# Second attention layer: the load of the next tile to be normalised is issued ahead of the store of the finished one

**Profiler page.** One profiled execution on the slowest core, in us unless ns is written; L12 is line 12 of the kernel. 1 busy time (PEld: TensorE's weight loads), 2 busy tenths in 40 slices (PEclk: granted clock), 3 DMA queues, 4 the chain that ended last, 5 costly groups with the idle time before them and its releaser, 6 DMA issues.

```text
span 1856.0 us, 31367 instructions; the slowest of 8 cores (1832.1 to 1856.0 us)
## 1 busy us (share of the span) xinstructions
PE 1625.3 (88%) x11044; PEld 933.5 (50%) x11044; DVE 1195.6 (64%) x2119; ACT 1005.1 (54%) x1360; POOL 230.8 (12%) x244
## 2 busy tenths in 40 slices
PE   2497877765899999999988888988879999999998
PEld 2265555543454445444456655665644545454544
DVE  4276787777767677776734545445657676767773
ACT  3386777764554545454545555555535455454543
POOL 1001000000221111111101110101111121111110
PEclk9698988887999999999999989999989999999999
DMA  9997475554067101011030111110310101010100
GB/s 172 253 303 240 147 205 174 190 182 144 6 111 140 46 24 46 35 35 46 24 105 2 69 69 70 69 69 35 127 58 23 46 24 46 24 46 24 46 23 24
DMA packets 57992, 163.33 MB, mean 88 GB/s; under 512 B 5856, under 2 KB 6112, under 8 KB 57840
## 3 DMA queue, kind: packets, MB, share of 16 engines
q1 hardware_dynamic: 46064, 132.49, 21.7%
q0 software_dynamic: 11776, 28.84, 7.8%
HBM read 147.16 MB, written 31.46 MB: 96 GB/s over the span
## 4 chain that ended last, share of the span: by engine, by line
PE 66%; DVE 12%; DMA 9%; issue 6%; ACT 4%; SPq 1%; POOL 1%; DVEq 0%; ACTq 0%; POOLq 0%
PE pb L664 24%; PE pb L651 22%; PE pb L719 3%; DMA warena<-wr_t 3%; PE pbf L760 2%; DMA xt<-r_hbm 2%; PE pbf L640 2%; PE pb L760 1%; PE pbf L778 1%; DMA r_hbm<-xt 1%; PE pb L640 1%; DMA stage<-w_t 1%; PE pb L553 1%; PE pb L778 1%; DVE sa L1320 1%
## 5 line engine op out<-in xcount | busy, mean ns | idle before, releaser
L651 PE MATMUL pb<-w,xqT 128*128 128x512 fp8e4 x2048 | 473.1, 382 | 7.3 <-DVE hbuf L1480 4.4
L664 PE MATMUL pb<-w,hqT 128*128 128x512 fp8e4 x2048 | 452.0, 379 | 0.0
L664 PEld LDWEIGHTS pb<-w,hqT 128*128 128x128 bf16 x2048 | 199.1, 98 | 234.3
L651 PEld LDWEIGHTS pb<-w,xqT 128*128 128x128 bf16 x2048 | 196.6, 99 | 224.6 <-issue 15.1
L1061 ACT ACTIVATE hbuf<-hbuf 128x1024 f32<-128x1024 f32 x128 | 134.5, 1051 | 144.8 <-DVE hbuf L1480 141.3
L1055 ACT ACTIVATE hqT<-pb,cst 128x1024 bf16<-128x1024 f16 x64 | 71.3, 1114 | 174.1 <-PE pb L640 174.1
L1066 ACT ACTIVATE sqjunk<-hbuf 128x1024 bf16<-128x1024 f32 x128 | 135.0, 1055 | 9.7 <-ACT hbuf L1061 1.1
L1480 DVE SCALAR_TENSOR_TENSOR hbuf<-pb,warena 128x512 f32<-128x512 f32 x128 | 93.9, 747 | 65.5 <-PE pb L651 62.7
L1480 DVE SCALAR_TENSOR_TENSOR hbuf<-pb,fx,b1r 128x512 f32<-128x512 f32 x128 | 94.0, 747 | 65.4 <-PE pb L651 62.7
L719 PE MATMUL pb<-xnT,warena 128*128 128x256 bf16 x1024 | 131.5, 293 | 3.7 <-ACT kT L1121 3.4
L719 PEld LDWEIGHTS pb<-xnT,warena 128*128 128x128 bf16 x1024 | 105.9, 105 | 23.9 <-issue 5.0
(11 more groups left out here) (245 smaller groups left out, 2507.4 us busy)
## 6 DMA issues: line engine op xcount, KB each, us to landing
w<-w_t SPq DMA_DIRECT2D x32, 1024.0 KB, 16.3
xt<-r_hbm SPq DMA_DIRECT2D x53, 512.0 KB, 4.0
w<-w_t SPq DMA_DIRECT2D x34, 512.0 KB, 7.5
r_hbm<-xt SPq DMA_DIRECT2D x25, 512.0 KB, 2.6
stage<-w_t SPq DMA_DIRECT2D x22, 512.0 KB, 6.1
y<-xt SPq DMA_DIRECT2D x16, 512.0 KB, 2.9
r_hbm<-xt POOLq DMA_DIRECT2D x8, 512.0 KB, 6.9
xt<-x POOLq DMA_DIRECT2D x8, 512.0 KB, 9.5
```

The lines of the kernel that those rows point to most:

```text
L651: m = e.matmul(pb[cb % 4][:], xqT[:, 128 * ic:128 * ic + 128], W8[:, 4096 * cb + 512 * ic:4096 * cb + 512 * ic + 512], start=(ic == 0), st ...
L664: m = e.matmul(pb[4 + oh][:], hqT[:, 128 * hc:128 * hc + 128], W8[:, o:o + 512], start=(hc == 0), stop=(hc == 31))
```

**Old kernel.**

- time, median of 3 runs (lowest to highest): 1853.4 us (1851.38 to 1853.63)
- profiled execution, span of the slowest core (core 1): 1856.0 us
- spans of the 8 cores: 1832.1 to 1856.0 us
- the layer that is changed, 953 to 1363 us: 410 us, PE busy 352.66, DVE 210.17, ACT 220.56 us, granted clock 0.93, DMA share 0.20
- feed-forward after it, 1363 to 1856 us: 493 us, PE busy 481.12 us, granted clock 0.99
- feed-forward before it, 500 to 953 us: 453 us, PE busy 451.64 us, granted clock 1.00

**Computes.**

```python
x = x + _L0_attn_a_ref(_layernorm(x), ...)
x = x + _L0_ffn_ref(_layernorm(x), ...)
x = x + _L0_attn_b_ref(_layernorm(x), ...)
x = x + _L0_ffn_ref(_layernorm(x), ...)

def _L0_attn_b_ref(x, Wq, bq, Wk, bk, Wv, bv, Wo, bo, proj):
    Q, K, V = (heads(Wq, bq), heads(Wk, bk), heads(Wv, bv))
    qf = _phi(Q, proj)      # exp(u - sq) / sqrt(128) + 1e-6, 128 features a head
    kf = _phi(K, proj)
    ...
    kv = jnp.einsum('bhncm,bhncd->bhnmd', kf, vc)
    S_prev = jnp.cumsum(kv, axis=2) - kv
    inter_num = jnp.einsum('bhncm,bhnmd->bhncd', qf, S_prev)
    A = jnp.einsum('bhncm,bhnem->bhnce', qf, kf) * mask
    intra_num = jnp.einsum('bhnce,bhned->bhncd', A, vc)
    out = (inter_num + intra_num) / (inter_den + intra_den + EPS)[..., None]
    ...
    return out @ Wo.T + bo
```

**Change tried.** In each group SyncE issues the load of tile 2gg+4, to be normalised, first. Then it stores tile 2gg-1, loads the residual of tile 2gg+1, and loads tile 2gg+5, as before.

```diff
@@ -356,11 +356,12 @@
         load_resid(0)
         load_resid(1)
         for gg in range(8):
+            if gg < 6:
+                load_norm(2 * gg + 4)
             if gg:
                 store(2 * gg - 1)
                 load_resid(2 * gg + 1)
             if gg < 6:
-                load_norm(2 * gg + 4)
                 load_norm(2 * gg + 5)
             if gg == 6:
                 e.wait_ge(S["a_bln"], 16)
```

**Effect.** Faster: a run takes 1.8% less time than it did.

| | before | after |
|---|---|---|
| profiled execution, slowest core | 1856.0 us | 1819.3 us |
| spans of the 8 cores | 1832.1 to 1856.0 us | 1808.0 to 1819.3 us |
| ratio of the times, 95% interval | | 0.9824 [0.9805, 0.9842] |

The ratio is worth 1853.18 us x 0.0176 = 32.6 us (29.3 to 36.1), or 1820.6 us. (The plain median of the four times after, 1834.8 us, holds executions in which the cores of one die had a lower clock; the ratio leaves them out.) The time fell further than forecast: 1831 us had been predicted, and 1824 us as the lowest.

What follows compares the result with a forecast made beforehand. The prediction took a loop of waits through store and load in the second attention layer as the bound; five groups each saving 4.76 us less about 0.3 us gave 22.3 us, hence 1831 us, between 1824 and 1840 us.

Steps and rivals of the forecast that it cites:

- the loop of store, load and statistics: Second attention layer: VectorE's residual add, SyncE's store, landing, load, then statistics; VectorE idles 5.31 us in a typical group.
- a part of the wait would not be saved: Delayed groups of the second attention layer: the state update then waits for its matmul, 3.09 us in group 0.
- VectorE's cast of the state: Second attention layer: the cast takes 0.70 us in group 0, against 1.93 us in a delayed group.
- group 0 as the measure of a group without the wait: Second attention layer: group 0, no store ahead of its load, takes 46.46 us; a delayed group 51.22 us, 4.76 us more.
- the residual that group 0 hasn't got: Second attention layer: the residual ahead of the mask, absent in group 0, takes back about 0.3 us.
- The mis-sized term: Gain of the five groups of the second attention layer, from group 0's length: 5 x 4.46 = 22.3 us.
- the clock only as a risk: Denser TensorE gets a lower clock in this layer or the next feed-forward, kernel near 1858 us; chance of slower 0.02.

**Why the prediction had the way right and the size wrong.**

**Main cause.** In five groups of the second attention layer VectorE waited 28.3 us in all for the tile to be normalised, because SyncE loaded it only after the store ahead of it had landed. The change takes that wait to nothing, and the five groups went from 256.8 to 222.4 us: 34.4 us less, for 32.6 us (29.3 to 36.1) less in the kernel. More went than the wait itself. The runs price it group by group:

| group of | VectorE's wait | cast | 32 projection matmuls | granted clock | length |
|---|---|---|---|---|---|
| changed kernel | 0 | 0.70 us | 3.66 us | 1.00 | 44.48 us |
| load issued right behind the store, without waiting for its landing | 2.13 us | 1.92 us | 3.65 us | 1.00 | 45.38 us |
| kernel before, GpSimd's add moved off the cast | 5.29 us | 0.70 us | 3.65 us | 1.00 | 47.32 us |
| kernel before, TensorE kept at work in the wait | 5.31 us | 1.93 us | 3.65 us | 1.00 | 48.57 us |
| kernel before | 5.31 us | 1.93 us | 6.31 us | 0.93 | 51.22 us |

Row three against row one: a wait of 5.29 us with nothing else costs 2.84 us, so 2.45 us of it were free, time in which VectorE would have waited for TensorE anyhow. Row four against row three: the longer cast costs 1.25 us. Row five against row four: the clock costs 2.65 us. Together 2.84 + 1.25 + 2.65 = 6.74 us in this group. Row two wasn't used for these prices, and it fits them: 2.13 us of wait and 1.22 us of longer cast, less 2.45 us, are 0.90 us, the measured 45.38 - 44.48. Over the five groups of the slowest core before, the waits beyond the free part are 28.3 - 5 x 2.45 = 16 us, the casts 5 x 1.2 = 6 us, and what is left of the 34.4 us, some 12 us, is the clock. On the other seven cores the same sum leaves 5.7 to 9.6 us for it.

**Right: the loop of store, load and statistics, and that it would open.** The forecast said that the load would be issued about 14 us ahead of the store, and land before VectorE asks. In the trace after, it is issued at 1110.13 us and the store at 1124.99 us, and VectorE waits for no tile in the five groups. It also said that a part of the wait would not be saved, because the update of the state then waits for its matmul: it waits 2.04 us after, less than the 3.09 us that the forecast took from group 0.

**Right: the cast.** The forecast had seen that VectorE's cast of the state takes 1.93 us in a group with the wait and 0.70 us in one without, and 0.70 us it is after. The cause is GpSimd's add of the bias to the residual tile, which ran before from 1152.10 us, with the cast from 1152.86 us:

```profile
1152.10 2.13 POOL L451 TENSOR_TENSOR rx<-rx,xt 128x1024 f32<-128x1024 f32 x1
```

With this add moved away from it, and the wait kept, the cast took 0.70 us in all five groups. The Trainium skill, "SBUF — State Buffer", section "Who interferes with whom", says that VectorE's casts in a two-port mode and GpSimd share a pair of ports as an exclusive lock, the later one blocking until the earlier is done; the trace agrees, as the add ended at 1154.23 us and the cast about 0.56 us later, somewhat less than its own 0.70 us.

**Wrong: group 0 as the measure of a group without the wait.** The forecast took group 0, whose load has no store ahead, as the length that the other groups would come to: 46.46 us, and 0.3 us more for the residual that group 0 hasn't got. The others came to 44.48 us. That made the gain of each group 4.46 us, 22.3 us in all, where it was 6.9 us on average (34.4 / 5). Group 0 waits for no store, but ahead of it TensorE stands idle for 4.65 us, because there is no output of an earlier tile to project, and the matmuls that follow run at the lower clock: 12 scores in 1.44 us against 0.83 us, 32 projections in 4.77 us against 3.65 us. With 16 matmuls put into this idle time group 0 went from 46.58 to 44.01 us and its granted clock from 0.93 to 1.00. So the model group carried a loss of 2.6 us of its own, unlike the groups it stood for. Its clock before was 0.93, as in the group of 51.22 us, and so the difference of the two left what the clock costs out of the gain. The mis-sized term is worth 5 x (46.76 - 44.48) = 11.4 us; with the 22.3 us that is 33.7 us, and the last 0.7 us of the 34.4 us are the groups before that weren't 51.22 us long.

**Unseen: the clock on the credit side.** The forecast had the clock only as a risk, with a denser TensorE being granted less. The profile before already held a sign against that: the layer stood at 0.93 with TensorE's idle times in it, the denser feed-forward at 1.00. Behind idle times of 1.11 and 3.07 us, with 1.7 us of work between them, the 32 matmuls took 6.31 us, and with transposes repeated in the second of them 3.65 us. That is the step between the two levels, 1.2 and 2.4 GHz, in part of a group. It doesn't come every time: in a group of core 0 before, behind 0.92 and 3.07 us of idle time, the 32 matmuls took 3.65 us. What decides between the two is not shown here. The Trainium skill, "TensorE: Matmul & The Clock Gate", section "What's actually happening", says that the lower clock is the default and that activity releases it; the runs agree, as work in the idle time ahead of group 0 took its clock from 0.93 to 1.00. The feed-forward behind took 492.0 us before and after, so nothing was given back there.

**What to carry to other kernels.**

A stretch of the same kernel that is free of a wait is a good model for the others only if its clock is theirs too: compare the durations of the same matmuls in both before using its length. A wait that left TensorE idle for some microseconds was priced here as the wait less the slack behind it, plus whatever other engines' work it made longer on the chain, plus the slow matmuls that may follow; the last differs from group to group, so it is read from several groups and cores. An in-order queue that waits for its store to land should issue ahead of that every load whose buffer is already free.

**What the runs showed of the hardware that was not expected.**

- Added work on TensorE made the kernel faster: 240 repeated transposes in idle time, ratio 0.9966 [0.9951, 0.9981].
- The same idle time doesn't always bring the clock down: behind 1.84 us of it 32 matmuls took 3.65 us, behind 1.85 us in the next group the same 32 took 5.30 us; behind 3.07 us they took 3.65 us on core 0 and 6.31 us on core 1.
- A load issued 0.4 us behind a store of the same size, without waiting for it, did overlap with it: VectorE's wait went from 5.1 to 5.3 us down to 2.1 to 2.8 us in four of five groups.
